# State of a chunked scan held in four groups of 32 partitions and read by small products

## The diff under test

The state moves to 128 partitions: chunk c of a slot and pair parity j have the 32 partitions from (2c + j) * 32, three slots of 128 columns each. The two chunks' states lie in different halves and are updated from half to half, in two buffers by slot. The block-diagonal copy is gone: a pair's two heads share 128 columns, their 16 rows each meet their own 64 columns because the new state terms are masked as they leave PSUM. That masking moves from one VectorE instruction to two ScalarE instructions. C is turned by products of 64x64 blocks into one bank of the ring, after the exponentials have left it. Columns of `y_sums` are ordered by pair parity. GpSimd masks the low part of the decays into two buffers, ahead of the root of the layer norm of the slot before. `upto` and `w_dt` move into a shared buffer, and the setup has one exponential and one head mask where it had two.

```diff
-        gained = sb("gained", SG, 2, SJ, P)
+        gained = sb("gained", P, SLOTS, P)
-        a_tri = sb("a_tri", P, 2, CH, dtype=F32R)
+        a_tri_hi = sb("a_tri_hi", P, CH, dtype=F32R)
+        a_tri_lo = sb("a_tri_lo", P, 2, CH, dtype=F32R)
-        state = sb("state", SG, 2, SJ, P)
-        state_diag = sb("state_diag", SG, 2, SJ, HB)
+        state = sb("state", P, 2, SLOTS, P)
...
# GpSimd
+            def before_stats(s):
+                t, i = s // SUBS, s % SUBS
+                if s == 0:
+                    e.wait_ge(state_added, START + 2)
+                elif i == 2 and t + 1 < TILES:
+                    pair, _, hi = CONV_PARTS[i][3][-1]
+                    e.wait_ge(conv_tap, (t + 1) * TPT + pair * TPP + hi)
+                else:
+                    e.wait_ge(rows_gated, START + s)
...
+                if s + 1 < NSUB:
+                    if not first:
+                        before_stats(s - 1)
+                    mask_low(s + 1)
                 if not first:
                     ln_root(s - 1)
                 if s + 1 < NSUB:
-                    mask_decays(s + 1)
+                    mask_high(s + 1)
...
# TensorE
-                def of_state(j):
+                def of_state(g):
+                    for j in range(2):
+                        for c in range(2):
+                            own = slice(c * CK, (c + 1) * CK)
+                            rows = slice((2 * c + j) * Q, (2 * c + j + 1) * Q)
+                            mm = e.matmul(y_sums[own, j, g * P:(g + 1) * P], cs[rows, g], state[rows, s % 2, g],
+                                          start=False, stop=True, tile_position=((2 * c + j) * Q, c * CK),
+                                          skip_group_check=True)
-                    for c in range(2):
-                        own = slice(c * CK, (c + 1) * CK)
-                        mm = e.matmul(y_sums[own, j, 0:HB], cs[:, j, own], state_diag[:, c, j], start=False, stop=True,
-                                      tile_position=(0, c * CK), skip_group_check=True)
...
-                for j in range(SJ):
-                    mm = e.transpose(turned[0:SG, j, HB:HB + P], bc_scaled[:, 1, j * SG:(j + 1) * SG], ident[:])
+                e.wait_ge(decay_exps_ready, s + 1)
+                for g in range(SLOTS):
+                    for c in range(2):
+                        own = slice(c * CK, (c + 1) * CK)
+                        mm = e.matmul(ring[1][own, g * CK:(g + 1) * CK], bc_scaled[own, 1, g * SROWS:(g + 1) * SROWS],
+                                      ident[own, own], start=True, stop=True, tile_position=(c * CK, c * CK),
+                                      skip_group_check=True)
                 mm.then_inc(c_transposed, 1)
-                e.wait_ge(decay_exps_ready, s + 1)
...
-                            mm = e.matmul(ring[c][g * Q:(g + 1) * Q, j * P:(j + 1) * P], bc_scaled[own, 0, pair * Q:(pair + 1) * Q],
+                        mm = e.matmul(ring[0][at:at + Q, pair // 2 * P:(pair // 2 + 1) * P],
+                                      bc_scaled[own, 0, pair * Q:(pair + 1) * Q],
...
                 if not first:
-                    e.wait_ge(cs_stored, s + 1)
                     y_transpose(s - 1)
...
-                e.wait_ge(state_spread, s + 1)
-                for j in range(SJ):
-                    mm = of_state(j)
+                e.wait_ge(cs_stored, s + 1)
+                e.wait_ge(state_added, START + 2 * s + 1)
+                for g in range(SLOTS):
+                    mm = of_state(g)
...
# ScalarE
-            def spread_state(s):
-                e.wait_ge(state_added, START + 2 * s + 1)
-                for g in range(PAIR_GROUPS):
-                    own = slice(g * Q, (g + 1) * Q)
-                    a = act(state_diag[own, :, :, g * P:(g + 1) * P], state[own], ACT.Copy)
-                a.then_inc(state_spread, 1)
+            def mask_gain(s):
+                e.wait_ge(state_product, START + s + 1)
+                e.wait_ge(state_added, START + 2 * s)
+                for half in range(2):
+                    own = slice(half * HD, (half + 1) * HD)
+                    a = act(gained[:, :, own], ring[0][:, 0:SLOTS * P].rearrange("p (g d) -> p g d", g=SLOTS)[:, :, own],
+                            ACT.Identity, scale=pair_mask[:, half:half + 1])
+                a.then_inc(state_gain, 1)
...
# VectorE
-                e.wait_ge(state_product, START + s + 1)
-                e.tensor_tensor(gained[:], ring_banks[0:SG, :, 0:SJ * P].rearrange("p c (j d) -> p c j d", j=SJ),
-                                pair_mask[:].unsqueeze(1).unsqueeze(1).to_broadcast([SG, 2, SJ, P]), ALU.mult).then_inc(state_gain, 1)
...
-                for j in range(SJ):
-                    ins = e.scalar_tensor_tensor(out=state[:, 1, j], in0=state[:, 0, j], scalar=e_all[:, 0, s, j:j + 1],
-                                                 in1=gained[:, 0, j], op0=ALU.mult, op1=ALU.add)
+                for g in range(SLOTS):
+                    ins = e.scalar_tensor_tensor(out=state[SROWS:P, s % 2, g], in0=state[0:SROWS, s % 2, g],
+                                                 scalar=e_all[0:SROWS, s, g:g + 1], in1=gained[0:SROWS, g],
+                                                 op0=ALU.mult, op1=ALU.add)
...
-                for j in range(SJ):
-                    ins = e.scalar_tensor_tensor(out=state[:, 0, j], in0=state[:, 1, j], scalar=e_all[:, 1, s, j:j + 1],
-                                                 in1=gained[:, 1, j], op0=ALU.mult, op1=ALU.add)
+                for g in range(SLOTS):
+                    ins = e.scalar_tensor_tensor(out=state[0:SROWS, (s + 1) % 2, g], in0=state[SROWS:P, s % 2, g],
+                                                 scalar=e_all[SROWS:P, s, g:g + 1], in1=gained[SROWS:P, g],
+                                                 op0=ALU.mult, op1=ALU.add)
```

More of the change, by code:

```diff
@@ L54 @@
 HB = DI // 2
-PAIR_GROUPS = 3
-SG = PAIR_GROUPS * Q
-SJ = HEADS // (2 * PAIR_GROUPS)
+SLOTS = ZC // 2
+SROWS = 2 * Q
 SN = HEADS * NS
@@ L107 @@
 GN_CONSTS = ["to_group", "from_group"]
-CONSTS = ["w_dt", "neg_a", "dt_bias", "ident", "after", "w_xbc", "w_bc", "w_conv", "b_conv", "upto", "upto_rel", "ones"]
+CONSTS = ["w_dt", "neg_a", "dt_bias", "ident", "after", "w_xbc", "w_bc", "w_conv", "b_conv", "upto", "upto_rel", "same_chunk"]
 LATE_CONSTS = ["w_z", "d_chan", "head_mask", "c_sel", "pair_mask", "chan", "w_out"]
@@ L141, in build @@
         w_z_lo = sb("w_z_lo", P, KC, DI, dtype=F32R)
-        w_dt = sb("w_dt", P, KC, Q)
         w_out = sb("w_out", P, ZC, C)
@@ L150, in build @@
         c_sel = sb("c_sel", P, P)
-        pair_mask = sb("pair_mask", SG, P)
-        gained = sb("gained", SG, 2, SJ, P)
-        head_mask = sb("head_mask", SG, SG // NS)
+        pair_mask = sb("pair_mask", P, 2)
+        gained = sb("gained", P, SLOTS, P)
+        head_mask = sb("head_mask", P, SROWS // NS)
         dt_bias = sb("dt_bias", P, HEADS)
         neg_a = sb("neg_a", P, HEADS)
-        upto = sb("upto", P, P)
         upto_rel = sb("upto_rel", P, CK)
@@ L175, in build @@
         to_from = sb("to_from", P, NSUB, 2, HEADS)
-        e_all = sb("e_all", SG, 2, NSUB, SJ)
+        e_all = sb("e_all", P, NSUB, SLOTS)
         a_hi = sb("a_hi", P, NSUB * HEADS, dtype=F32R)
@@ L201, in build @@
         after = mix_flat[:, 0:P]
-        ones = mix_flat[:, P:P + 2 * SG].rearrange("p (c n) -> p c n", c=2)
-        groups_at = P + 2 * SG + KC * GROUPS
-        to_group = mix_flat[:, P + 2 * SG:groups_at].rearrange("p (k g) -> p k g", k=KC)
+        same_chunk = mix_flat[:, P:2 * P]
+        groups_at = 2 * P + KC * GROUPS
+        to_group = mix_flat[:, 2 * P:groups_at].rearrange("p (k g) -> p k g", k=KC)
         from_group = mix_flat[0:GROUPS, groups_at:groups_at + C]
+        upto_at = groups_at + C
+        upto = mix_flat[:, upto_at:upto_at + P]
+        w_dt = mix_flat[:, upto_at + P:upto_at + P + KC * Q].rearrange("p (k n) -> p k n", k=KC)
         bc_m = sb("bc_m", P, CK)
@@ L209, in build @@
         bc_scaled = sb("bc_scaled", P, 2, SN)
-        cs = sb("cs", SG, SJ, P)
+        cs = sb("cs", P, SLOTS, CK)
         x_dt = sb("x_dt", P, 2, DI)
@@ L216, in build @@
             "p (c n k) -> p c n k", c=len(FIRST_PE), n=TAPS)
-        e_total = [y[0:SG, 0:NSUB * HEADS], bc_scaled[0:SG].rearrange("p k n -> p (k n)")]
-        e_masked = y[0:SG, NSUB * HEADS:2 * NSUB * HEADS]
+        e_total = y[:, 0:NSUB * HEADS]
+        e_masked = y[:, NSUB * HEADS:2 * NSUB * HEADS]
         sp0, sp1, sp2 = a_lo, y[:, 0:NSUB * HEADS], y[:, NSUB * HEADS:2 * NSUB * HEADS]
-        state = sb("state", SG, 2, SJ, P)
-        state_diag = sb("state_diag", SG, 2, SJ, HB)
+        state = sb("state", P, 2, SLOTS, P)
         ln_st = sb("ln_st", P, 2, 6)
@@ L320, in build @@
         state_gain = sem("state_gain")
-        state_spread = sem("state_spread")
         bc_tap = sem("bc_tap")
@@ L368, in _ @@
             bufs = dict(
```

(112 more changed lines are left out.)

## What the kernel has to compute

```python
zxbcdt = xf @ W_in                       # 384 -> z 768, xBC 800, dt 12
dt = softplus(zxbcdt[..., DI + CONV_DIM:] + dt_bias)
xBC = silu(conv3x3_depthwise(xBC) + b_conv)      # x 768, B 16, C 16
# X = x * dt, A = -exp(A_log) * dt, in chunks of 64:
A_cumsum = cumsum(A, -1);  L = exp(segsum(A))
Y_diag = einsum('bclhn,bcshn,bhcls,bcshp->bclhp', C, B, L, X)
states = einsum('bclhn,bhcl,bclhp->bchpn', B, exp(A_cumsum[..., -1:] - A_cumsum), X)
new_states = einsum('bhzc,bchpn->bzhpn', exp(segsum(A_last)), states)   # the scan over the chunks
Y_off = einsum('bclhn,bchpn,bhcl->bclhp', C, new_states[:, :-1], exp(A_cumsum))
y = Y_diag + Y_off + x * D
y = layernorm(y) * gamma + beta;  y = y * silu(z);  out = y @ W_out
```

## Baseline

| what | value |
|---|---|
| time, median of 3 runs | 838.52 us (838.5 to 838.94) |
| the profiled execution: its time | 839.24 us |
| its span on the slowest core | 837.5 us |
| TensorE busy in the span | 745.0 us (89%), 6768 matmuls |
| VectorE busy | 721.1 us (86%) |
| ScalarE busy | 603.2 us (72%) |
| GpSimd busy | 217.8 us (26%) |
| granted TensorE clock, mean of the 8 cores | 0.975 to 0.981 |
| chain that ended last | PE 67%, ACT 13%, DVE 10%, issue 4% |

### Profiler output for the unedited kernel

How to read it: one execution, slowest core, us unless ns; L and a number is a source line. 1 busy time by engine, 2 the same in 40 slices (tenths; PEclk the granted TensorE clock), 3 DMA queues, 4 the chain that set the end, 5 groups by cost and what they waited for, 6 DMA issues and landing times.

```text
span 837.5 us, 17216 instructions; the slowest of 8 cores (832.5 to 837.5 us)
## 1 busy us (share of the span) xinstructions
PE 745.0 (89%) x6768; PEld 615.9 (74%) x6768; DVE 721.1 (86%) x1167; ACT 603.2 (72%) x1215; POOL 217.8 (26%) x213
## 2 busy tenths in 40 slices
PE   0399598999999999999999999999989995899995
PEld 0244386778787878877787887778777785899995
DVE  4689499999999999999999999999994652499996
ACT  0254559787977888797978888797877851588884
POOL 2003723112111222211121221112113100155655
PEclk9999889999999999999999999999999998799999
DMA  8800000000000000000000000000000100011111
GB/s 251 270 2 1 0 1 2 1 21 1 21 2 20 2 20 21 1 20 2 20 2 20 7 15 20 1 20 2 21 1 20 40 6 17 11 58 58 58 58 67
DMA packets 17776, 24.67 MB, mean 29 GB/s; under 512 B 2816, under 2 KB 14240, under 8 KB 17312
## 3 DMA queue, kind: packets, MB, share of 16 engines
q1 hardware_dynamic: 17696, 23.57, 8.8%
HBM read 17.28 MB, written 6.29 MB: 28 GB/s over the span
## 4 chain that ended last, share of the span: by engine, by line
PE 67%; ACT 13%; DVE 10%; issue 4%; SPq 3%; POOL 1%; DMA 1%; DVEq 0%; POOLq 0%; ACTq 0%
PE proj L576 12%; PE proj L528 7%; PE proj L565 7%; PE turned L810 5%; PE y_sums L685 5%; DVE conv_out L1151 4%; PE y_sums L695 4%; PE ring L820 3%; PE ring L730 3%; PE y_sums L820 3%; PE turned L710 2%; PE turned L584 2%; ACT y_affine L850 2%; PE proj L515 2%; ACT conv_out L850 2%
## 5 line engine op out<-in xcount | busy, mean ns | idle before, releaser
L1151 DVE SCALAR_TENSOR_TENSOR conv_out<-conv_in,w_conv,conv_out 128x512 f32<-128x512 f32 x336 | 260.8, 834 | 6.1 <-ACT conv_out L850 6.1
L433 POOL TENSOR_TENSOR ln_rs<-ln_vm,minus_half 128x1 f32<-128x1 f32 x32 | 17.6, 549 | 450.9 <-DVE ln_vm L1379 450.9
L576 PE MATMUL proj<-gate,w_out 128*128 128x256 f32 x540 | 121.8, 380 | 1.0 <-DVE xb L1207 0.7
L576 PEld LDWEIGHTS proj<-gate,w_out 128*128 128x128 f32 x540 | 101.2, 190 | 15.5 <-issue 2.1
L850 ACT ACT_TABLE_LOAD x66 | 84.7, 1283 | 2.4 <-PEq L1487 1.3
L850 ACT ACTIVATE gate<-proj 128x512 f32<-128x512 f32 x48 | 28.2, 588 | 59.5 <-PE proj L565 59.3
L850 ACT ACTIVATE y_affine<-turned,chan 128x128 f32<-128x128 f32 x192 | 70.0, 461 | 1.4 <-PE turned L584 1.4
L850 ACT ACTIVATE state_diag<-state 32x512 f32<-32x512 f32 x96 | 59.8, 623 | 1.3 <-DVE state L1347 0.6
L850 ACT ACTIVATE x_d<-conv_out,d_chan 128x128 f32<-128x128 f32 x192 | 59.3, 393 | 0.0
L565 PE MATMUL proj<-xz_hi,w_z_hi 128*128 128x256 f32 x288 | 53.3, 293 | 4.4 <-issue 4.4
L685 PE MATMUL y_sums<-state_diag,cs 96*64 96x384 f32 x256 | 48.4, 499 | 8.9 <-ACT state_diag L850 8.9
(11 more groups left out here) (178 smaller groups left out, 1716.7 us busy)
## 6 DMA issues: line engine op xcount, KB each, us to landing
xb<-in_x SPq DMA_DIRECT2D x8, 768.0 KB, 13.2
out<-gate SPq DMA_DIRECT2D x32, 192.0 KB, 1.9
xres<-in_x SPq DMA_DIRECT2D x15, 384.0 KB, 3.6
gate<-in_w_xbc SPq DMA_DIRECT2D x1, 1152.0 KB, 9.5
conv_out<-in_w_z SPq DMA_DIRECT2D x1, 1152.0 KB, 7.2
w_out<-in_w_out SPq DMA_DIRECT2D x1, 1152.0 KB, 11.6
conv_in<-in_x SPq DMA_DIRECT2D x1, 384.0 KB, 5.6
xres<-in_band_c SPq DMA_DIRECT2D x1, 220.5 KB, 2.7
```

The source lines that it names most:

```text
L433: e.tensor_tensor(ln_rs[:, 0:1], ln_vm[:, 0:1], minus_half[:, 0:1], ALU.pow).then_inc(y_rstd, 1)
L576: mm = e.matmul(proj[1][:, n * HALF:(n + 1) * HALF], w_out[:, k, m * P:(m + 1) * P], gate[:, h, k], start=(k == 0), stop=(k == ZC - 1))
L1151: e.scalar_tensor_tensor(out=acc, in0=conv_in[:, c, dy:ROWS + dy, dx:dx + W], scalar=w_conv[:, c, tap:tap + 1], in1=acc, op0=ALU.mult, op1 ...
```

## A guess before measuring

It took VectorE and TensorE as both full in the scan's body, with VectorE limiting the gain there, and TensorE alone in the last tile. Gains of 5, 4 and 1 us sum to 10: 828.5 us, 8 in 10 between 819 and 838.

## On the chip

The kernel now needs 1.2% less time.

| | before | changed |
|---|---|---|
| time, median of 4 runs | 838.51 us | 828.48 us |
| ratio to before, 95% interval | | 0.9877 (0.9861 to 0.9894) |
| the profiled execution: time, span of the slowest core | 839.24, 837.5 us | 828.12, 826.3 us |
| TensorE busy | 745.0 us | 742.1 us |
| VectorE busy | 721.1 us | 700.1 us |

The kernel is 10.0 us (1.2%) faster. Executions in which a core's granted clock fell for a long stretch are left out of the ratios here (one of the four of the changed kernel, 926.17 us), so a ratio can stand beside a higher median.

What follows compares the result with a forecast made beforehand.

Steps and rivals of the forecast that it cites:

- VectorE's work is unchanged: Body of the scan: VectorE loses the mask, 0.67 us a slot, but two more state updates cost another 0.61.
- Only VectorE's idle time can be won, 5 us of 10: Body of the scan: VectorE is full, idle 2 of 100 us at most over some 500 us; 5 us taken.
- About 1 us a slot freed on TensorE: TensorE, each slot: cheaper state part, less the longer turning of C, frees about 1 us.
- The state's part: TensorE, each slot: 1.8 us with waiting becomes 0.66 us, if four small products run side by side.
- the masked evictions: ScalarE, each slot: two of 192 columns, 0.4 us each, replace the 1.87 us block-diagonal copy; about 1 us less.
- The last four slots: End of the scan, without convolution, TensorE alone full: its freed 1 us a slot counts in full, about 4 us.
- The shorter setup: Setup ahead of the scan: being shorter, it gives about 1 us.
- The way to a slower kernel: GpSimd's early low mask delays small VectorE instructions after the statistics 0.5 us in 32 slots: 16 us, 844.5 us; slower 0.11.

## Afterwards

### Why the prediction was right, and where it was wrong

The predicted time (828.5 us) was met by 828.48, and so close a hit is luck. The sum was 5 us in the stretch with convolution, 4 in the last four slots and 1 in the setup. By GpSimd's roots the slowest core measured 12.1, 1.2 and -0.2 us, and lost 1.9 behind them. All three terms were mis-sized, and the first rested on a wrong reading.

**The main cause.** The kernel got faster because two chains of nearly the same length were shortened together, so neither part of the change gains much alone. One is VectorE's, with convolution taps held up by GpSimd's multiplications; the other is TensorE's, with ScalarE's copies in it. With GpSimd's low mask moved away from the taps in the old kernel, and nothing else but the waits that its shared buffers need, VectorE's work fell by 5 us in 100, yet a tile of four slots stayed at 75.16 us (whole kernel: 0.45% faster). With the new state layout but the low mask back beside the taps, a tile took 75.55 us (whole kernel 0.8% slower). With both, it takes 73.56 us, and the stretch with convolution (27 slots) is 12.1 us shorter.

**"VectorE's work is unchanged" failed.** This was the wrong step. For the state's own instructions it came close: the mask of 0.67 us went and two updates came, 1.89 us a slot before and 1.76 after. But the move of GpSimd's low mask stood in the prediction only as a danger, and what it gives VectorE was put at nothing. Before, one tap of 0.34 us took 1.46 us beside the low mask; 336 taps took 260.8 us, and 237.9 after (834 and 767 ns each), because 44 of them ran beside a multiplication of GpSimd before, at 1.45 us on average, and 17 after. The page "SBUF — State Buffer" of the Trainium skill, section "Who interferes with whom", says that a VectorE instruction with two inputs in SBUF contends with a GpSimd instruction that reads SBUF, and that one with at most one such input doesn't, outside VectorE's two-port modes. The traces agree, with a tap (two inputs in SBUF) at 1.46 us beside the mask and the statistics (one input, in PSUM) at 554 ns beside it, 551 ns before. A TENSOR_SCALAR of 128 columns, with one tensor input, was held too, and no run shows in which mode it ran.

**"Only VectorE's idle time can be won, 5 us of 10" was therefore mis-sized.** The stretch with convolution gave 12.1 us. The limit was drawn from VectorE at 97.96 of 100 us, but that busy time held waiting that shows as busy. The thought behind it, that time freed on TensorE is worth little while VectorE is full, holds: with the new state layout and the low mask beside the taps the stretch took 509.1 us, 505.0 before. But it would have given nothing, not 5 us. What limits now is TensorE: with 0.35 us of useless products added in each slot a tile became 0.32 us longer per slot, while 0.55 us more for VectorE in each slot cost nothing.

**"About 1 us a slot freed on TensorE": 0.4 us measured.** This is the size that the body's gain follows. The state's part was to fall to 0.66 us a slot and took 0.88 (25.6 us in 29 slots; 1.51 before). The product of the new terms, taken as unchanged at 0.66 us, rose to 0.86, and the turning of C from 0.38 to 0.56. So the busy time of these three fell by 0.24 us a slot only (2.55 to 2.31), and all of TensorE's by 0.11 (362.45 to 360.32 us in 20 slots). Two waits went, for the block-diagonal copy and for the copy of C, 6.5 and 4.5 us in the 20 slots, but the wait ahead of the z projection grew from 2.4 to 7.2 us, for nothing that the profile names. On core 5, from which these figures are, work and waiting together make 8.0 us less in 20 slots (375.84 to 367.83); the other seven slots gave the rest. On ScalarE the masked evictions were put at 0.4 us and took 416 ns each, but ScalarE had slack.

**The last four slots: forecast 4 us, measured 1.2.** There the whole 1 us a slot was to count. But in these slots TensorE waited only 0.4 us for the block-diagonal copy and 1.7 us for the copy of C in all, and in the changed kernel the wait ahead of the z projection rose from 1.0 to 2.9 us. What was left is the busy time, 59.37 to 58.30 us. By TensorE's products with the masked decays as the mark, it is 2.3 us, still well short of 4.

**The shorter setup: forecast 1 us, none to be seen.** The first slot's root starts at 123.07 and 123.24 us on the cores compared. TensorE's first product with the masked decays starts at 104.47 and 103.22 there, so the setup was 1.25 us shorter by it and the first slot gave that back; but over the eight cores this start lies between 101.2 and 104.5 us before and between 100.9 and 104.5 changed, with medians of 103.3 and 103.1. A gain of 1 us cannot be told from these differences between cores.

**A loss on one core.** From slot 31 to the end the slowest core lost 1.9 us, nearly all ahead of the first transposes of layer 1 (22.9 and 24.7 us to them). The same 36 recorded products there took 5.91 us before and 7.01 in the changed kernel, where the granted clock was 0.77 from 675 to 690 us. TensorE is idle for 3.3 us just ahead of them in both kernels. That is one core's clock, not a longer stage: on core 0 of the changed kernel, with a granted clock of 1.00 there, the same products took 4.29 us, and from slot 31 to the end the eight cores took 145.5 to 149.1 us (median 146.2), before 145.5 to 147.1 (median 147.0). The time of the kernel is that of its slowest core, and here that was the one with 149.1.

**The way to a slower kernel did not come.** The small instructions after the statistics were feared to be held up by the low mask, since one of 128 columns had taken 1025 ns. They took 154 and 144 ns in both kernels, though the mask ran until 307.18 us and one of them started at 306.83.

Left open: why the new state layout with the late mask is slower than the kernel before. On core 6 slots 0 to 27 took 509.1 us against 505.0; seven tiles that are 0.4 us longer and one dip of the clock of 1.1 us make up about 3.8 of these 4.1. No run shows why the tiles are longer, nor what makes up the rest of the 6.5 us by which the whole kernel is slower.

### What to carry to other kernels

An engine's busy time may hold waiting for another engine: compare one instruction's shortest and mean time in the same group (here 0.74 and 0.83 us) before calling its work fixed, and try to put GpSimd's multiplications beside VectorE instructions that read PSUM. When two engines are both at 96 to 98 of 100 us, judge a change by whether it shortens both chains: of the two halves here one gave 0.45% and the other lost, and the two together gave 1.2%. The busy share alone does not tell which engine sets the pace (with 0.55 us a slot added VectorE was busy for 97.7 of 100 us, and the kernel was none the slower); adding a known cost to each in turn does.

### What the runs showed of the hardware

- GpSimd held up a VectorE TENSOR_SCALAR of 128x128 but not one of 128x1 (154 ns) that started while the mask still ran. The first started 0.53 us after the high mask and took 1.03 us; in the setup it started 0.23 us after a GpSimd addition and took 1.17 us. Both times it ended 0.08 us after GpSimd's instruction. The hold works the other way too: in the changed kernel with the low mask put back beside the taps, a low mask that started 0.12 us after a tap took 1.95 us where 1.47 is usual.
- The same 24 recorded products for the new state terms took 0.65 us on six positions of the array with two PSUM banks, and 0.86 us on four positions with one bank. Which of the two matters was not tried.
- A gap of TensorE's may or may not be followed by a dip of its clock. In the changed kernel with the low mask put back (core 6) TensorE was busy for 3.06 of 5 us and then was granted 0.56 of full speed for 3 us, so mostly the lower of its two levels, 1.2 GHz; three matmuls of 512 columns took 1.48 us there, 0.85 a little later, and that slot lasted 19.25 us in place of 18.15. Two tiles later, at the same place with 3.12 of 5 us busy, the clock stayed at 1.00, so what decides it is not shown. Stretches of 5 and 3 us, same columns as the windows above:

```profile
323.00:328.00 5.00, 3.06 (x66) 2.64 (x64) 4.90 (x11) 3.28 (x6) 0.00 (x0) 1.00 0.02 5
328.00:331.00 3.00, 3.00 (x12) 2.64 (x13) 2.87 (x9) 1.23 (x2) 1.98 (x3) 0.56 0.17 52
...
475.20:480.20 5.00, 3.12 (x70) 2.70 (x66) 4.90 (x11) 3.28 (x6) 0.00 (x0) 1.00 0.01 3
480.20:483.20 3.00, 3.00 (x17) 2.57 (x18) 2.88 (x9) 1.75 (x3) 2.10 (x3) 1.00 0.16 47
```
